# Rows of C and B of a selective scan: spread over the partitions by DMA instead of by TensorE and ScalarE, in a reordered scan

## The chip, the cores and the metric

One core of one Trainium2 chip. The metric is device microseconds of the kernel, median over runs. The engines are TensorE (PE, its weight loads PEld), VectorE (DVE), ScalarE (ACT), GpSimd (POOL) and SyncE (SP), which here only issues DMAs.

## What is computed

A block of three parts over x of 2 sequences x 1024 steps x 128 channels: a Mamba block, attention with a SwiGLU, and an MLP, with norms and residuals. The change is in the Mamba block's selective scan, whose reference is

```
Bp, Cp = ssm_p[..., :16], ssm_p[..., 16:32]      # ssm_p = x_ssm @ x_proj_w.T
delta = softplus(dt_raw @ dt_w.T + dt_b);  A = -exp(A_log)
def step(h, inp):
    dA = exp(d_t[:, :, None] * A)
    h = dA * h + d_t[:, :, None] * B_t[:, None, :] * x_t[:, :, None]
    return h, sum(h * C_t[:, None, :], axis=-1)
y = scan(step) + x * D_skip                       # 256 channels, 16 states
```

The element of B or C for a state and a time step is the same for all channels. With channels on partitions, a row of B or C (one state, 512 steps) has to be on all 128 partitions before it can be multiplied.

## The kernel before, in words

The two sequences (`BATCH`) are done one after the other in a hardware loop (`Fori`) on POOL, ScalarE, VectorE and TensorE; SP's part is written out. Within a sequence 1024 steps are `NC` = 2 chunks of `CT` = 512, and 256 channels are `NH` = 2 halves of 128 partitions. The scan goes over `NPAIR` = 32 pairs k = (chunk, state), chunk k // 16, state k % 16; a pair is two halves.

For pair k: ScalarE writes the two decays exp(delta x -a) to PSUM (L497). The drive delta x u x B is one 128x1024 product, by VectorE from a B row in PSUM (`drive`, L761) or, for the ten pairs in `POOL_PAIRS`, by POOL from a B row in SBUF (`pool_drive`, L346). VectorE runs one `tensor_tensor_scan` for each half (L808). POOL multiplies both states by the C row in SBUF (L360, written to `hc_sb`), and TensorE adds the products up over the states in PSUM with an identity as weights (`sums`, L1059). The last pair's product is VectorE's, from a C row in PSUM (`last_product`, L781).

How rows get to all partitions: x_proj gives B and C on partitions 0 to 31, three times over (96 partitions, `wbc_sb`). They are split in three bf16 parts (`bc1_sb`, `bcrest_sb` by L706, `bc_sb` by L713), and TensorE multiplies `bc_sb` with a selecting matrix of `selbc_sb` (`spread`, L1021), which puts the row on all 128 partitions of a PSUM bank. For VectorE's drives it stays there (banks 0 and 1). For POOL, which reads no PSUM, TensorE writes rows to one bank (`ROW_BANK_S`, function `row`) and ScalarE copies each to SBUF: `store_c_row` (L457, `crow_sb`, 4 slots) and `store_b_row` (L465, `brow_sb`, 2 slots). `row_ready` and `row_stored` alternate on that one bank. On partitions 0 to 31 `bcrest_sb` holds the whole fp32 value of B and C, since `less1` is 0 there.

The order of each engine is written out by hand, by the number k in its loop: TensorE issues the B row of pair k+2, rows for POOL, conv(3) at k = 0, the sums of k-2, and other projections at fixed k; ScalarE the decays, the row stores, tanh and dt pieces at fixed k; VectorE drive k+1, scan k and pieces of gating; POOL drive k+2 where it has one, then product k. All waits are on semaphores (`S[...]`), whose thresholds are `count(name, k)` = turn x number per turn + k. SP waits for the sum ahead of the last norms, loads x for the next turn (L261), then stores the two halves of the output (L264).

`crow_sb` and `pooldrive_sb` are used again as buffers of the MLP (`gelu_sb`) and of attention.

Of the kernel before, what the change touches and what calls it, by code (L numbers as in the profile page):

```python
# [21 lines left out]
POOL_PAIRS = (3, 7, 11, 15, 17, 20, 22, 25, 27, 30)  # L22
# [13 lines left out]
def offsets(cols):  # L36
# [19 lines left out]
    "brep_ready": NPAIR - len(POOL_PAIRS), "row_ready": NPAIR + len(POOL_PAIRS), "row_stored": NPAIR + len(POOL_PAIRS) - 1,  # L56
# [16 lines left out]
def build(nc, x, wts, cst, convw, b2, out):  # L73
# [5 lines left out]
    with ctx:  # L79
# [46 lines left out]
        selbc_sb = sb("selbc_sb", [128, 32, 128], bf16)  # L126
# [8 lines left out]
        NDRV, NPD, NST, NHC, NCROW, NBROW = 4, 4, 12, 6, 4, 2  # L135
# [48 lines left out]
        B_ALONE = 10  # L184
# [21 lines left out]

        def c_row(k):

            return k + pool_pairs(k + 3)

        def b_row(p):
            return c_row(p - 3) + 1
# [26 lines left out]

        def turns(b):  # L240

            return lambda name, k: b * SIGNALS[name] + k
# [27 lines left out]
        def _(pool):  # L270
# [5 lines left out]
            nc.gpsimd.tensor_scalar(wbc_sb[:, :, :, :],  # L276
                                    W("xp").rearrange("p (h n) -> p h n", h=NH)[:, :, 0:32]
                                    .rearrange("p h (a n) -> p h a n", a=1).to_broadcast([128, NH, 3, 32]),
                                    0.5, 1.0, ALU.mult, ALU.mult)
# [8 lines left out]
            for n, scale in ((0, 0.5), (1, 1.0)):  # L288
                last = nc.gpsimd.tensor_scalar(selbc_sb[:, 16 * n:16 * n + 16, :],
                                               C("sel")[:, 16 * n:16 * n + 16].rearrange("p (n a) -> p n a", a=1)  # L290
                                               .to_broadcast([128, 16, 128]), scale, 1.0, ALU.mult, ALU.mult)
# [18 lines left out]
            with pool.Fori(0, BATCH) as b:  # L310
# [59 lines left out]
        def _(act):  # L370
# [24 lines left out]
            with act.Fori(0, BATCH) as b:  # L395
                count = turns(b)
                act.wait_ge(loaded, 32)
                nc.scalar.activation(a_sb[:, :], W("alog"), ACT.Exp).then_inc(S["a_ready"], 1)
# [25 lines left out]
                def bc_part2(c):  # L424
                    act.wait_ge(S["bcrest_ready"], count("bcrest_ready", c + 1))
                    nc.scalar.activation(bc2_sb[0:96, :], bcrest_sb[0:96, :],
# [26 lines left out]
                def store_c_row(k):  # L453
                    act.wait_ge(S["row_ready"], count("row_ready", c_row(k) + 1))
                    if k >= NCROW:
                        act.wait_ge(S["hc_ready"], count("hc_ready", k - NCROW + 1))
                    nc.scalar.activation(crow_sb[:, k % NCROW, :], bank(ROW_BANK_S),  # L457
                                         ACT.Copy).then_inc(S["row_stored"], 1)

                def store_b_row(p):  # L460
                    m = pool_pairs(p)
                    act.wait_ge(S["row_ready"], count("row_ready", b_row(p) + 1))
                    if m >= NBROW:
                        act.wait_ge(S["pooldrive_ready"], count("pooldrive_ready", m - NBROW + 1))
                    nc.scalar.activation(brow_sb[:, m % NBROW, :], bank(ROW_BANK_S),  # L465
                                         ACT.Copy).then_inc(S["row_stored"], 1)

# [18 lines left out]
                act.wait_ge(S["nega_ready"], count("nega_ready", 1))  # L486

                for k in range(NPAIR):
# [23 lines left out]
                    if k == 2:  # L512
                        tanh_x(3)
# [22 lines left out]
                    if k == 24:  # L536
                        act.wait_ge(S["h1_ready"], count("h1_ready", 1))
                        squares(h1_sb[:, 0:CT], 2)
                    if k == 26:
                        rstd(count, 2, 0, bank(MEANSQ[2]))  # L540
                    if k == 29:
                        store_q(0)
                    if k == 30:
# [80 lines left out]
                for u in range(8):  # L624
                    m = u % MM
                    if u == 4:
# [5 lines left out]
                for c in range(NC):  # L632
                    rstd(count, 8 + c, 0)
# [11 lines left out]
        def _(dve):  # L645
# [22 lines left out]
            with dve.Fori(0, BATCH) as b:  # L668
# [35 lines left out]
                def bc_rest(c):  # L704
                    dve.wait_ge(S["bc1_ready"], count("bc1_ready", c + 1))
                    nc.vector.scalar_tensor_tensor(out=bcrest_sb[0:96, :], in0=bc1_sb[0:96, :],  # L706
# [4 lines left out]
                def bc_parts(c):  # L711
                    dve.wait_ge(S["bc2_ready"], count("bc2_ready", c + 1))
                    nc.vector.scalar_tensor_tensor(out=bc_sb[0:96, c, :], in0=bc2_sb[0:96, :],  # L713
                                                   scalar=C("less2")[0:96, :], in1=bcrest_sb[0:96, :],
# [8 lines left out]
                dve.wait_ge(S["a_ready"], count("a_ready", 1))  # L723
                nc.vector.tensor_scalar(nega_sb[:, :], a_sb[:, :], -1.0, None, ALU.mult).then_inc(S["nega_ready"], 1)
# [50 lines left out]
                def last_product(h):  # L775

                    i = 2 * NPAIR - 2 + h
                    dve.wait_ge(S["row_ready"], count("row_ready", c_row(NPAIR - 1) + 1))
# [6 lines left out]
                for k in range(NPAIR):  # L785
# [10 lines left out]
                    for h in range(NH):  # L796
# [15 lines left out]
                        if k == 18:  # L812
                            finish_y(0, h)
                    if k in (1, 3):
                        gate_x(2 + k // 2)
# [8 lines left out]
                    if k == 22:  # L824
                        add_mamba(0)
                    if k == 27:
# [116 lines left out]
                first_norm(count, 16 * b + 32, 8)  # L943
# [23 lines left out]
        def _(pe):  # L967
# [10 lines left out]
            with pe.Fori(0, BATCH) as b:  # L978
# [57 lines left out]
                def row(r, n, c):  # L1036

                    if r >= 1:
                        pe.wait_ge(S["row_stored"], count("row_stored", r))
                    pe.wait_ge(S["bcparts_ready"], count("bcparts_ready", c + 1))  # L1040
                    spread(bank(ROW_BANK_S), n, c).then_inc(S["row_ready"], 1)
# [37 lines left out]
                conv(2)  # L1079
                pe.wait_ge(setup_pool, 3)  # L1080
                pe.wait_ge(S["bcparts_ready"], count("bcparts_ready", 1))
                spread_b(0)
                row(0, NSTATE, 0)
# [21 lines left out]
                for k in range(NPAIR):  # L1105
                    if k + 2 < NPAIR and k + 2 not in POOL_PAIRS:
                        spread_b(k + 2)
                    if k + 3 in POOL_PAIRS:
                        row(b_row(k + 3), (k + 3) % NSTATE, (k + 3) // NSTATE)
                    if k + 1 < NPAIR:  # L1110
                        row(c_row(k + 1), NSTATE + (k + 1) % NSTATE, (k + 1) // NSTATE)
                    if k == 0:
                        conv(3)
                    if k >= 2:
                        sums(k - 2)
                    if k in (7, 26):
                        skip(k // NSTATE)
                    if k == 4:
                        x_proj_dt(1)
                    if k == 5:  # L1120
# [3 lines left out]
                    if k == 20:  # L1124
                        out_proj(0)
                    if k == 24:
                        meansq(count, 2)
                    if k == 28:
                        q_proj(0)
                    if k == 29:  # L1130
                        k_proj(0)
                sums(NPAIR - 2)
# [192 lines left out]
                for c in range(NC):  # L1325
                    meansq(count, 8 + c)
# [77 lines left out]
```

## Time and profile before

| | us |
|---|---|
| median of 3 runs (lowest, highest) | 529.46 (524.67, 529.84) |
| the profiled execution | 529.21 |
| its span in the trace | 527.4 |
| first scan, first to last state | 33.24 to 156.50 |
| second scan | 289.62 to 412.68 |

In the trace times count from the span's start. A window's row gives its length, then busy time and number of instructions of each engine, the granted TensorE clock as a share of full speed, the mean busy share of the 16 DMA engines and what they moved. A timeline row gives start, duration, engine, line, operation, what is written and read, and in brackets the idle time ahead and what ended it.

### The profile page before, as it was taken

The numbers are of one execution on the slowest core, as the hardware profiler recorded it, in microseconds if no ns is written. First come the engines' busy times: TensorE is split into PE (matmuls) and PEld (weight loads), VectorE is DVE, ScalarE is ACT, GpSimd is POOL, SyncE is SP. The second block draws the span as 40 slices with busy tenths as digits, with TensorE's granted clock in tenths as the row PEclk, the third lists the DMA queues.
The fourth block names the chain that finished last, engine by engine and source line by source line (L and its number), as shares of the span: only waits on it lengthen the run. The fifth ranks groups of instructions, "written<-read, shape, count | busy, mean of one in ns | idle before, by whom it ended". The sixth has DMA issues, their size and how long they took to land. (4 is left out here: it accounts for less than half of the span.)

```text
span 527.4 us, 6361 instructions
## 1 busy us (share of the span) xinstructions
PE 422.4 (80%) x1776; PEld 177.9 (34%) x1776; DVE 376.8 (71%) x407; ACT 298.9 (57%) x525; POOL 226.5 (43%) x118
## 2 busy tenths in 40 slices
PE   3757975978998779888965888767989976997985
PEld 1312422323343332333731332222334333332345
DVE  3789799797986666664258879989799667475615
ACT  4557786554751317655734869755566223486482
POOL 3526789997970000001000777999699100000010
PEclk9968999869899999999998789998789999999999
DMA  6000000000000000001010000000000000000011
GB/s 236 0 0 1 2 0 0 1 1 0 0 1 1 1 1 1 1 0 41 2 45 0 1 0 1 0 1 1 1 0 1 2 0 1 1 2 0 1 40 42
DMA packets 1768, 5.69 MB, mean 11 GB/s; under 512 B 320, under 2 KB 320, under 8 KB 1600
## 3 DMA queue, kind: packets, MB, share of 16 engines
q1 hardware_dynamic: 1728, 5.21, 2.7%
q8 instruction: 18, 0.29, 0.2%
q14 instruction: 22, 0.18, 0.1%
HBM read 4.16 MB, written 1.05 MB: 10 GB/s over the span
## 5 line engine op out<-in xcount | busy, mean ns | idle before, releaser
L360 POOL TENSOR_TENSOR hc_sb<-state_sb,crow_sb 128x1024 f32<-128x1024 f32 x62 | 146.9, 2380 | 85.9 <-DVE state_sb L808 81.5
L1059 PE MATMUL ps<-hc_sb,c_sb 128*128 128x512 f32 x256 | 137.0, 663 | 11.8 <-POOL hc_sb L360 8.8
L497 ACT ACTIVATE ps<-delta_sb,nega_sb 128x512 f32<-128x512 f32 x128 | 85.7, 688 | 34.6 <-DVE state_sb L808 27.1
L365 POOL TENSOR_TENSOR delta_sb<-delta_sb,b_sb 128x512 f32<-128x512 f32 x4 | 4.2, 1039 | 185.9 <-DVE delta_sb L941 185.9
L1021 PE MATMUL ps<-bc_sb,selbc_sb 96*128 96x512 bf16 x128 | 47.9, 413 | 43.9 <-ACT brow_sb L465 15.1
L1059 PEld LDWEIGHTS ps<-hc_sb,c_sb 128*128 128x128 f32 x256 | 50.2, 205 | 62.2 <-issue 39.8
L761 DVE TENSOR_TENSOR drive_sb<-du_sb,ps 128x1024 f32<-128x1024 f32 x44 | 53.7, 1220 | 14.2 <-PE ps L1021 10.7
L808 DVE TENSOR_TENSOR_SCAN state_sb<-ps,drive_sb 128x512 f32<-128x512 f32 x48 | 56.0, 1207 | 10.2 <-ACT ps L497 10.2
L808 DVE TENSOR_TENSOR_SCAN state_sb<-ps,carry_sb,drive_sb 128x512 f32<-128x512 f32 x40 | 49.0, 1268 | 0.3
L569 ACT ACTIVATE state_sb<-ps 128x512 f32<-128x512 f32 (+3 forms) x80 | 35.6, 529 | 20.9 <-PE ps L1210 16.5
L346 POOL TENSOR_TENSOR pooldrive_sb<-du_sb,brow_sb 128x1024 f32<-128x1024 f32 x20 | 47.1, 2356 | 0.0
L1021 PEld LDWEIGHTS ps<-bc_sb,selbc_sb 96*128 96x128 bf16 x128 | 12.6, 100 | 98.2 <-ACT crow_sb L457 28.5
L457 ACT ACTIVATE crow_sb<-ps 128x512 f32<-128x512 f32 x62 | 36.2, 584 | 9.8 <-PE ps L1021 9.8
L1161 PE MATMUL ps<-delta_sb,l_sb 32*128 32x512 f32 (+3 forms) x192 | 22.3, 533 | 12.7 <-DVE negmax_sb L846 4.7
L924 DVE TENSOR_TENSOR hc_sb<-hc_sb,state_sb 128x2048 f32<-128x2048 f32 (+3 forms) x14 | 25.7, 1834 | 8.0 <-ACT state_sb L569 7.8
L808 DVE TENSOR_TENSOR_SCAN state_sb<-ps,carry_sb,pooldrive_sb 128x512 f32<-128x512 f32 x24 | 29.4, 1269 | 2.0 <-ACT ps L497 1.0
L846 DVE TENSOR_REDUCE negmax_sb<-ps 128x4 f32<-128x512 f32 (+3 forms) x16 | 23.8, 1488 | 8.9 <-PE ps L1165 8.7
L1200 PE MATMUL ps<-l_sb,delta_sb 32*128 32x512 f32 (+3 forms) x192 | 26.0, 529 | 4.7 <-DVE farmax_sb L846 3.2
L465 ACT ACTIVATE brow_sb<-ps 128x512 f32<-128x512 f32 x20 | 12.0, 598 | 29.5 <-PE ps L1021 29.5
L846 DVE TENSOR_REDUCE farmax_sb<-ps 128x4 f32<-128x2048 f32 x8 | 18.3, 2292 | 12.7 <-PE ps L1161 12.7
L972 PE MATMUL ps<-sq_sb,c_sb 128*128 128x512 f32 x36 | 20.7, 674 | 7.5 <-DMA c_sb<-cst 6.6
L991 PE MATMUL ps<-xn_sb,wconv_sb 128*128 128x512 f32 x48 | 26.7, 708 | 0.0
(174 smaller groups left out, 617.2 us busy)
## 6 DMA issues: line engine op xcount, KB each, us to landing
x_sb<-x SPq DMA_DIRECT2D x3, 512.0 KB, 3.6
w_sb<-wts SPq DMA_DIRECT2D x1, 1365.0 KB, 8.8
out<-out_sb SPq DMA_DIRECT2D x4, 256.0 KB, 2.1
state_sb<-convw SPq DMA_DIRECT2D x1, 512.0 KB, 6.6
c_sb<-cst SPq DMA_DIRECT2D x1, 337.0 KB, 5.4
w_sb<-wts SPq DMA_DIRECT2D x1, 314.5 KB, 5.7
b_sb<-b SPq DMA_DIRECT2D x1, 0.5 KB, 6.3
```

The costliest lines, as they stand in the source:

```text
L346: nc.gpsimd.tensor_tensor(pooldrive_sb[:, slot:slot + 2, :], du_sb[:, p // NSTATE, :, :], twice(brow_sb[:, m % NBROW, :]), ALU.mult).then_ ...
L360: nc.gpsimd.tensor_tensor(hc_sb[:, slot:slot + 2, :], state_sb[:, st:st + 2, :], twice(crow_sb[:, k % NCROW, :]), ALU.mult).then_inc(S["hc ...
L457: nc.scalar.activation(crow_sb[:, k % NCROW, :], bank(ROW_BANK_S), ACT.Copy).then_inc(S["row_stored"], 1)
L497: nc.scalar.activation(decay(2 * k + h), delta_sb[:, c, h, :], ACT.Exp, scale=nega_sb[:, NSTATE * h + n:NSTATE * h + n + 1]).then_inc(S["d ...
L569: nc.scalar.activation(probs(v // 4)[:, h, q0:CT], bank(st_bank(v), q0, CT), ACT.Exp).then_inc(S["probs_ready"], 1)
L761: nc.vector.tensor_tensor(drive_sb[:, slot:slot + 2, :], du_sb[:, k // NSTATE, :, :], twice(bank(b_bank(j))), ALU.mult).then_inc(S["drive_ ...
L808: nc.vector.tensor_tensor_scan(state_sb[:, i % NST, :], decay(i), d, first, ALU.mult, ALU.add).then_inc(S["state_ready"], 1)
L846: nc.vector.tensor_reduce(to, banks(UNIT_BANK[w], HEADS)[:, :, 0:k1 - k0], AX.X, ALU.max, negate=True).then_inc(S["headmax_ready"], 1)
L991: last = mm(bank(IN_BANK[u]), wconv_sb[:, j, 128 * half:128 * half + 128], xn_sb[:, c * CT + j:c * CT + j + CT], start=(j == 0), stop=(j = ...
L1021: return mm(to, selbc_sb[0:96, n, :], bc_sb[0:96, c, :], start=True, stop=True)
L1059: mm(bank(Y_BANK + h), C("ident"), hc_sb[:, (2 * k + h) % NHC, :], start=(k % NSTATE == 0), stop=(k % NSTATE == NSTATE - 1)).then_inc(S["h ...
L1200: mm(bank(st_bank(v), q0, CT), k_sb[rows, j * 128:(j + 1) * 128], q_sb[rows, at], start=True, stop=False)
```

## The change

C rows for pairs 0 to 30 and the B rows of the POOL pairs are no longer made by TensorE and stored by ScalarE. SP issues a DMA for each: the source is one partition of `bcrest_sb` (512 fp32, 2 KB) with a repeat of 128, the destination one slot of `crow_sb` or `brow_sb` on 128 partitions. `bcrest_sb` has a copy for each chunk. The factor 0.5 of the B selection moves into `wbc_sb`, and `selbc_sb` keeps 17 of 32 rows. Each slot has its own semaphore. The C row of the last pair is still TensorE's.

Beside it the order changes: other `POOL_PAIRS` (still ten), POOL's drives three pairs ahead (was two), sums three pairs behind (was two) with 8 product slots (was 6), conv(3) ahead of the loop, several pieces moved by a pair or two. The hardware loops become Python loops, so that thresholds are constants; `a_sb` and `nega_sb` are made once; the last turn no longer prepares a third sequence; SP loads x behind all rows of a turn.

```diff
-POOL_PAIRS = (3, 7, 11, 15, 17, 20, 22, 25, 27, 30)
+POOL_PAIRS = (4, 7, 14, 17, 19, 22, 24, 26, 28, 30)
...
-        bcrest_sb = sb("bcrest_sb", [128, CT])
+        bcrest_sb = sb("bcrest_sb", [128, NC, CT])
...
-        NDRV, NPD, NST, NHC, NCROW, NBROW = 4, 4, 12, 6, 4, 2
+        NDRV, NPD, NST, NHC, NCROW, NBROW = 4, 4, 12, 8, 4, 2
...
-                n = (b + 1) % BATCH
-                sp.wait_ge(S["sum_ready"], NC * (b + 1))
-                sp.dma_start(x_sb[:, :], x[:, n * SEQ:(n + 1) * SEQ]).then_inc(x_loaded, 16)
+                count = turns(b)
+
+                def load_c_row(k):
+
+                    c, n, slot = k // NSTATE, k % NSTATE, k % NCROW
+                    if n == 0:
+                        sp.wait_ge(S["bcrest_ready"], count("bcrest_ready", c + 1))
+                    if k >= NCROW:
+                        sp.wait_ge(S["hc_ready"], count("hc_ready", k - NCROW + 1))
+                    elif b > 0:
+                        sp.wait_ge(S["gelu_ready"], MM * NC * b)
+                    sp.dma_start(crow_sb[:, slot, :],
+                                 bcrest_sb[NSTATE + n:NSTATE + n + 1, c:c + 1, :].to_broadcast([1, 128, CT])
+                                 ).then_inc(S[CROW_LOADED[slot]], 16)
+
+                def load_b_row(p):
+
+                    m = pool_pairs(p)
+                    if p >= NSTATE:
+                        sp.wait_ge(S["bcrest_ready"], count("bcrest_ready", 2))
+                    if m >= NBROW:
+                        sp.wait_ge(S["pooldrive_ready"], count("pooldrive_ready", m - NBROW + 1))
+                    sp.dma_start(brow_sb[:, m % NBROW, :],
+                                 bcrest_sb[p % NSTATE:p % NSTATE + 1, p // NSTATE:p // NSTATE + 1, :]
+                                 .to_broadcast([1, 128, CT])
+                                 ).then_inc(S[BROW_LOADED[m % NBROW]], 16)
+
+                for k in range(NPAIR - 1):
+                    load_c_row(k)
+                    if k + 4 in POOL_PAIRS:
+                        load_b_row(k + 4)
+                if b + 1 < BATCH:
+                    sp.wait_ge(S["sum_ready"], NC * (b + 1))
+                    sp.dma_start(x_sb[:, :], x[:, (b + 1) * SEQ:(b + 2) * SEQ]).then_inc(x_loaded, 16)
...
-            with pool.Fori(0, BATCH) as b:
+            for b in range(BATCH):
...
-                    pool.wait_ge(S["row_stored"], count("row_stored", b_row(p) + 1))
+                    pool.wait_ge(S[BROW_LOADED[m % NBROW]], count(BROW_LOADED[m % NBROW], 16 * (m // NBROW + 1)))
...
-                    if k + 2 in POOL_PAIRS:
-                        pool_drive(k + 2)
+                    if k + 3 in POOL_PAIRS:
+                        pool_drive(k + 3)
                     pool.wait_ge(S["state_ready"], count("state_ready", 2 * k + 2))
-                    pool.wait_ge(S["row_stored"], count("row_stored", c_row(k) + 1))
+                    pool.wait_ge(S[CROW_LOADED[k % NCROW]], count(CROW_LOADED[k % NCROW], 16 * (k // NCROW + 1)))
...
-                    if k < NPAIR - 1:
-                        store_c_row(k)
-                    if k + 3 in POOL_PAIRS:
-                        store_b_row(k + 3)
...
-                dve.wait_ge(S["a_ready"], count("a_ready", 1))
-                nc.vector.tensor_scalar(nega_sb[:, :], a_sb[:, :], -1.0, None, ALU.mult).then_inc(S["nega_ready"], 1)
+                if b == 0:
+                    dve.wait_ge(S["a_ready"], 1)
+                    nc.vector.tensor_scalar(nega_sb[:, :], a_sb[:, :], -1.0, None,
+                                            ALU.mult).then_inc(S["nega_ready"], 1)
...
-                first_norm(count, 16 * b + 32, 8)
+                if b + 1 < BATCH:
+                    first_norm(count, 16 * b + 32, 8)
...
-                    if k + 3 in POOL_PAIRS:
-                        row(b_row(k + 3), (k + 3) % NSTATE, (k + 3) // NSTATE)
-                    if k + 1 < NPAIR:
-                        row(c_row(k + 1), NSTATE + (k + 1) % NSTATE, (k + 1) // NSTATE)
-                    if k == 0:
-                        conv(3)
-                    if k >= 2:
-                        sums(k - 2)
+                    if k == NPAIR - 2:
+                        last_row()
+                    if k >= 3:
+                        sums(k - 3)
...
                 for c in range(NC):
-                    meansq(count, 8 + c)
+                    if b + 1 < BATCH:
+                        meansq(count, 8 + c)
```

## Rows read from the trace of the kernel before

**Rows 1.** The page's part 1: busy us, share of the span, number of instructions.
```profile
PE 422.4 (80%) x1776; PEld 177.9 (34%) x1776; DVE 376.8 (71%) x407; ACT 298.9 (57%) x525; POOL 226.5 (43%) x118
```

**Rows 2.** Busy time by window: ahead of the scan, its start, and both scans.
```profile
24.75:33.24 8.49, 2.05 (x5) 0.26 (x4) 7.65 (x8) 2.45 (x4) 0.00 (x0) 0.84 0.00 0
33.24:45.00 11.76, 10.25 (x18) 3.83 (x18) 9.79 (x10) 9.34 (x17) 8.45 (x4) 0.68 0.00 1
33.24:156.50 123.26, 102.74 (x225) 39.96 (x226) 108.02 (x99) 81.32 (x143) 105.36 (x45) 0.89 0.00 1
289.62:412.68 123.06, 100.75 (x225) 39.15 (x226) 107.93 (x99) 81.48 (x143) 105.30 (x45) 0.90 0.00 1
```

**Rows 3.** VectorE's waits in the first scan: for whom, us, times, longest.
```profile
DVE state_sb L808 <- ACT ps L497: 5.6, 4, 3.2
DVE drive_sb L761 <- PE ps L1021: 5.4, 4, 3.6
DVE state_sb L808 <- POOL pooldrive_sb L346: 2.3, 1, 2.3
```

**Rows 4.** The page's part 5, groups by line: busy us, mean ns, idle before.
```profile
L360 POOL TENSOR_TENSOR hc_sb<-state_sb,crow_sb 128x1024 f32<-128x1024 f32 x62 | 146.9, 2380 | 85.9 <-DVE state_sb L808 81.5
...
L1021 PE MATMUL ps<-bc_sb,selbc_sb 96*128 96x512 bf16 x128 | 47.9, 413 | 43.9 <-ACT brow_sb L465 15.1
...
L761 DVE TENSOR_TENSOR drive_sb<-du_sb,ps 128x1024 f32<-128x1024 f32 x44 | 53.7, 1220 | 14.2 <-PE ps L1021 10.7
...
L457 ACT ACTIVATE crow_sb<-ps 128x512 f32<-128x512 f32 x62 | 36.2, 584 | 9.8 <-PE ps L1021 9.8
...
L465 ACT ACTIVATE brow_sb<-ps 128x512 f32<-128x512 f32 x20 | 12.0, 598 | 29.5 <-PE ps L1021 29.5
```

**Rows 5.** DMAs: by issue (KB, median us to landing), and the store's issue on SP.
```profile
out<-out_sb SPq DMA_DIRECT2D x4, 256.0 KB, 2.1
state_sb<-convw SPq DMA_DIRECT2D x1, 512.0 KB, 6.6
...
L264 SPq DMA_DIRECT2D out<-out_sb x4: 332/338/347, 264.4 to 524.9; - x4
```

**Rows 6.** DMA at work: two stores in 264:271 (packets, MB, share); loads, by window.
```profile
q1 hardware_dynamic: 288, 0.52, 19.9%
...
8.00:10.00 2.00, 2.00 (x3) 0.34 (x1) 1.26 (x4) 1.27 (x2) 1.24 (x3) 1.00 1.03 433
```

**Rows 7.** Timeline: where rows can begin, the first drive, POOL's last product, both batches.
```profile
24.01 0.74 DVE L706 SCALAR_TENSOR_TENSOR bcrest_sb<-bc_sb,c_sb,ps 96x512 f32<-96x512 bf16 x1
30.18 1.22 DVE L761 TENSOR_TENSOR drive_sb<-du_sb,ps 128x1024 f32<-128x1024 f32 x1
153.35 2.36 POOL L360 TENSOR_TENSOR hc_sb<-state_sb,crow_sb 128x1024 f32<-128x1024 f32 x1 [0.99 <-DVE state_sb L808]
280.39 0.74 DVE L706 SCALAR_TENSOR_TENSOR bcrest_sb<-bc_sb,c_sb,ps 96x512 f32<-96x512 bf16 x1
409.53 2.35 POOL L360 TENSOR_TENSOR hc_sb<-state_sb,crow_sb 128x1024 f32<-128x1024 f32 x1 [1.00 <-DVE state_sb L808]
```

**Rows 8.** Timeline at the turn from the first batch to the second.
```profile
267.21 1.12 PE L1073 MATMUL ps<-xn_sb,win_sb 128*128 128x512 f32 x2 [1.83 <-issue]
270.56 0.23 ACT L398 ACTIVATE a_sb<-w_sb 128x32 f32<-128x32 f32 x1 [3.26 <-issue]
270.91 0.18 DVE L724 TENSOR_SCALAR nega_sb<-a_sb 128x32 f32<-128x32 f32 x1 [2.22 <-ACT a_sb L398]
```

**Rows 9.** Timeline of TensorE: conv(2), conv(3), and the means near the end.
```profile
22.00 3.60 PE L991 MATMUL ps<-xn_sb,wconv_sb 128*128 128x512 f32 x8
35.51 6.23 PE L991 MATMUL ps<-xn_sb,wconv_sb 128*128 128x512 f32 x8
510.75 1.88 PE L972 MATMUL ps<-sq_sb,c_sb 128*128 128x512 f32 x4
512.46 1.05 PE L1333 MATMUL ps<-w_sb,crow_sb 128*128 128x128 f32 x8
```

More of the change, by code:

```diff
@@ L238, in twice @@
             return tile.rearrange("p (w t) -> p w t", w=1).to_broadcast([128, 2, CT])
+        CROW_LOADED = ["crow0_loaded", "crow1_loaded", "crow2_loaded", "crow3_loaded"]
+        BROW_LOADED = ["brow0_loaded", "brow1_loaded"]
         def turns(b):
@@ L274, in _ @@
             pool.wait_ge(loaded, 32)
[L276 to L279, printed above, removed]
+            for n, scale in ((0, 0.25), (16, 0.5)):
+                nc.gpsimd.tensor_scalar(wbc_sb[:, :, :, n:n + 16],
+                                        W("xp").rearrange("p (h n) -> p h n", h=NH)[:, :, n:n + 16]
+                                        .rearrange("p h (a n) -> p h a n", a=1).to_broadcast([128, NH, 3, 16]),
+                                        scale, 1.0, ALU.mult, ALU.mult)
             for h in range(NH):
@@ L287, in _ @@
             last.then_inc(setup_pool, 1)
[L288 to L291, printed above, removed]
+            for at, n in ((0, 16), (16, 1)):
+                src = C("sel")[:, 0:16] if at == 0 else C("sel")[:, 31:32]
+                last = nc.gpsimd.tensor_scalar(selbc_sb[:, at:at + n, :],
+                                               src.rearrange("p (n a) -> p n a", a=1)
+                                               .to_broadcast([128, n, 128]), 1.0, 1.0, ALU.mult, ALU.mult)
             last.then_inc(setup_pool, 1)
@@ L394, in _ @@
                 rstd(turns(0), c, 0)
-            with act.Fori(0, BATCH) as b:
+            for b in range(BATCH):
                 count = turns(b)
                 act.wait_ge(loaded, 32)
-                nc.scalar.activation(a_sb[:, :], W("alog"), ACT.Exp).then_inc(S["a_ready"], 1)
+                if b == 0:
+                    nc.scalar.activation(a_sb[:, :], W("alog"), ACT.Exp).then_inc(S["a_ready"], 1)
                 act.preload_act_table_set("exp_and_others")
@@ L451, in log1p @@
                                          bias=C("ones")[:, 0:1]).then_inc(S["log1p_ready"], 1)
[L453 to L466, printed above, removed]
                 def store_q(c):
@@ L535, in _ @@
                         act.preload_act_table_set(LN_EXP)
-                    if k == 24:
+                    if k == 25:
                         act.wait_ge(S["h1_ready"], count("h1_ready", 1))
                         squares(h1_sb[:, 0:CT], 2)
-                    if k == 26:
+                    if k == 27:
                         rstd(count, 2, 0, bank(MEANSQ[2]))
-                    if k == 29:
+                    if k == 30:
                         store_q(0)
-                    if k == 30:
+                    if k == 31:
                         store_k0()
@@ L625, in _ @@
                     m = u % MM
-                    if u == 4:
+                    if u == 4 and b + 1 < BATCH:
                         first_squares(16 * b + 32, 8)
@@ L667, in _ @@
             first_norm(turns(0), 16, 0)
-            with dve.Fori(0, BATCH) as b:
+            for b in range(BATCH):
                 count = turns(b)
@@ L705, in bc_rest @@
                     dve.wait_ge(S["bc1_ready"], count("bc1_ready", c + 1))
-                    nc.vector.scalar_tensor_tensor(out=bcrest_sb[0:96, :], in0=bc1_sb[0:96, :],
+                    nc.vector.scalar_tensor_tensor(out=bcrest_sb[0:96, c, :], in0=bc1_sb[0:96, :],
                                                    scalar=C("less1")[0:96, :],
@@ L811, in _ @@
                             last_product(h)
-                        if k == 18:
+                        if k == 19:
                             finish_y(0, h)
-                    if k in (1, 3):
-                        gate_x(2 + k // 2)
+                    if k in (1, 2):
+                        gate_x(1 + k)
                     if k == 7:
@@ L977, in _ @@
                 meansq(turns(0), c)
-            with pe.Fori(0, BATCH) as b:
+            for b in range(BATCH):
                 count = turns(b)
@@ L1034, in spread_b, with last_row @@
                     spread(bank(b_bank(j)), k % NSTATE, k // NSTATE).then_inc(S["brep_ready"], 1)
[L1036 to L1041, printed above, removed]
+                def last_row():
+                    pe.wait_ge(S["bcparts_ready"], count("bcparts_ready", NC))
+                    spread(bank(ROW_BANK_S), NSTATE, NC - 1).then_inc(S["row_ready"], 1)
                 def skip(c):
@@ L1079, in _ @@
                 conv(2)
+                conv(3)
                 pe.wait_ge(setup_pool, 3)
@@ L1082, in _ @@
                 spread_b(0)
-                row(0, NSTATE, 0)
                 def q_proj(c):
@@ L1123, in _ @@
                         in_proj_z((10, 12, 14, 16).index(k) + 4)
-                    if k == 20:
+                    if k == 21:
                         out_proj(0)
-                    if k == 24:
+                    if k == 25:
                         meansq(count, 2)
-                    if k == 28:
+                    if k == 29:
                         q_proj(0)
-                    if k == 29:
+                    if k == 30:
                         k_proj(0)
+                sums(NPAIR - 3)
                 sums(NPAIR - 2)
```

36 lines of the change are left out of this document (18 added, 18 removed).

## The prediction

> **What bounds the kernel now.** I read first the busy shares: no engine fills the span, TensorE leads with 80% and VectorE has 71% [rows 1]. Then the busy time by stretch: the scans take 123.3 us and 123.1 us of the 527.4 us, and in each VectorE is busy 108.0, POOL 105.4, TensorE 102.7 and ScalarE 81.3 us [rows 2]. The waits inside the first scan say what the remaining 15.2 us of VectorE are: 5.6 us for decays from ScalarE, 5.4 us for a B row from TensorE, 2.3 us for a drive from POOL [rows 3]. So VectorE paces the scan at 123.3 / 32 = 3.85 us a pair, with POOL close behind and short queues of TensorE and ScalarE in between. DMA is idle there (share 0.00).
>
> **What goes.** 62 C rows and 20 B rows for POOL are now a matmul of 413 ns (L1021, 128 of them) and a store of 584 or 598 ns on ScalarE [rows 4]. 82 matmuls are 33.9 us of TensorE, 62 x 584 + 20 x 598 = 48.2 us of ScalarE. One product of C by TensorE stays in each batch (the last pair). None of this engine time is on the path by itself; it is worth what VectorE's waits shrink by, at most 15.2 us a batch.
>
> **What is added.** Each row becomes a DMA on SP's queue: 31 C and 10 B rows a batch, 41 transfers of 128 x 2 KB = 262,144 bytes, all read from one partition. SP issues in order, and each issue takes some 0.34 us [rows 5], 14 us a batch on an otherwise idle queue. Behind a C row that waits for its slot (product k-4) stand the B rows, the next batch's x and the stores; nothing of the latter is due during the scan. The old row order had its wait on TensorE and ScalarE; the new one has it on POOL, where a late row holds every product and drive behind it, then the state slots (scan k waits for product k-6), then VectorE.
>
> **The price of a transfer.** The trace has no DMA that reads one SBUF partition from all engines, so I bound it. From below: the store of `out` is also 128 packets of 2 KB out of SBUF; two of them take 19.9% of 16 engines for 7 us, 22.3 us over 256 packets, 87 ns a packet [rows 6]; on 16 engines that is 8 x 87 ns = 0.70 us, and it lands 2.1 us after issue [rows 5]. From above: VectorE's drive takes in 4 KB of `du` per partition in 1.22 us [rows 4], 3.4 GB/s from one partition; at that rate a row is 78 us. Between them: the loads at full load reach 433 GB/s [rows 6], 27.1 GB/s for each of 16 engines, each busy with other partitions; an engine takes its packets one by one, so this is the most that any row shows one partition giving or taking. At that rate the row is 262,144 / 27.1 = 9.7 us; at the store's 87 ns a packet one by one, 11.1 us.
>
> I take 9.7 us. The reason is what the fast end demands: 41 rows inside the 128.6 us from `bcrest` (24.75) to the last product of POOL (153.35) [rows 7] are 84 GB/s out of one partition, three times what a row shows. Wide transfers are fast here because they use all partitions; this one widens only its destination. The one row against it is the load of `convw`, which reads one 4 KB row of DRAM 128 times and lands 6.6 us after issue behind other loads [rows 5]: a repeated source alone is no obstacle, but it is DRAM.
>
> The Trainium skill has the price that the trace lacks: "SBUF — State Buffer", "Door 1: The DMA port swizzle", gives every partition one of 16 ports for DMA, at about 27 GB/s a port, and a transfer on partitions 0 to 3 measured 27.6 GB/s. By it a row is 262,144 bytes at 27.2 GB/s, 9.6 us, and the total 1068 us, an estimate from that page. No run here shows it yet.
>
> **The sum.** With 9.7 us the queue is the bound: a slot is free again about 2.4 us after its row lands, when POOL's product has read it [rows 4], with up to three C rows and a B row still queued, so rows follow each other without a gap. The first is issued at 24.75, start and completion cost 2.1 + 0.34 - 0.65 = 1.8 us once, and row C30 lands at 24.75 + 1.8 + 41 x 9.7 = 424.3. Product 30, which starts at 153.35 now, starts 271 us later; what follows it (sums, last two products) is as before. In the second batch `bcrest` ends at 281.13 and product 30 starts at 409.53 [rows 7]: 281.13 + 1.8 + 397.7 - 409.53 = +271. Together +542.
>
> Other parts:
> - *Unrolled loops.* At the turn of the batch TensorE sits 1.83 us at "issue", ScalarE 3.26 us, and VectorE waits 2.22 us for `a_sb`, which is now made once [rows 8]. The convolution stands right behind `nega_sb` on VectorE and could start that much earlier, as TensorE's first matmul is done by then: -2.3 us with the issue of `nega_sb` (0 to -3).
> - *No work for a third batch.* In the last batch two means (four matmul records, 510.75 to 512.63) stand on TensorE directly ahead of the last product of the MLP, which starts at 512.46, behind nothing but them [rows 9]: -1.7 us (512.46 less 510.75). Two squares, four log/exp and two norms beside it had slack. The needless load of x goes too.
> - *Order of the scan.* conv(3) moves ahead of the scan. In the loop its 8 matmuls took 6.23 us; conv(2)'s took 3.60 [rows 9]. Placed ahead, TensorE ends it about 29.3 and the first B row 29.9, against the drive's start at 30.18 [rows 7]: hidden with 0.3 us to spare, and if that is gone the scan starts late by as much. Sums one pair later with NHC 8 leave POOL's wait for a free product slot where it was (before k, sums of k-4 are needed, issued one turn later). POOL's drives come one pair earlier, the 2.3 us wait goes. Of VectorE's 15.2 us I would expect 10 back per batch in a scan not held by rows; held by rows it is worth 0, for VectorE then waits anyway. The smaller `selbc` and the scale of `wbc` are setup, 0.
> - *Clock.* TensorE has 2 sums per 12.7 us in such a scan. After the quiet 8.5 us ahead of the scan the granted clock is 0.68 over the next 11.8 us [rows 2], part of it at 1.2 GHz of 2.4, and the same 8 matmuls cost 2.6 us more (6.23 against 3.60) [rows 9]. I charge 3 us where attention starts, twice: +6 (0 to +12).
>
> The profiled execution is 529.2 us (span 527.4 and 1.8 around it), 0.25 us under the median 529.46. 529.2 + 542 - 2.3 - 1.7 + 6 = **1073 us**.
>
> **Rivals.**
> - *A: the rows are hidden.* The partition serves all engines at once. It decides from 128.6 / 41 = 3.1 us a transfer; below it, POOL finds each row ready. Then the engine time counts: -20 (10 of 15.2 us twice) - 2.3 - 1.7 = 505 us, from 495 (all waits) to 525 (none). For it: the store of as many bytes lands in 2.1 us [rows 5] and the loads reach 433 GB/s [rows 6]. Against it: both spread over 128 partitions at both ends. The Trainium skill's "DMA: Bandwidth & Descriptors", "Anatomy of one DMA", would have 2.0 us plus bytes at 436 GB/s, 2.6 us, which is on this side; the store's 2.1 us is near it, for a wide source.
> - *B: halfway.* Reads overlap so that two packets at a time are served: 4.85 us, C30 lands at 24.75 + 1.8 + 198.9 = 225.4, +72 a batch, 529.2 + 144 - 4 = 669 us.
> - *C: a single DMA engine carries each row*, since the source is one partition: 128 x 87 ns = 11.1 us, C30 lands 328 us later, total 529.2 + 656 + 2 = 1187 us. It ends on the same side as the forecast; the profile tells them apart (one engine's share, 6%, against 16 engines held up).
>
> **Chances and range.** The forecast and C, both "one partition gives no more than one engine draws", 0.76 (C 0.10 of it); B 0.05, of which 0.01 comes out within 1%; A 0.19, of which 0.01 within 1%. The chance for A is not smaller because no row shows this source. A measurement of this kernel can tell about 1% from no change. Faster 0.18, same 0.02, slower 0.80. Range 800 to 1210: the top is 11.1 us a row with the clock's worst (1187 + 6 and some), the bottom takes in most of B, 6.4 us a row. The likeliest case's own range is 1040 to 1195.
>
> **What would show it.** In the profile after: a median from issue to landing for `crow_sb` and `brow_sb` of several row times (some 30 us, since they queue), C rows landing 10 us apart; POOL's product idle released by DMA `crow_sb`, some 270 us a batch; busy times of TensorE and ScalarE 34 and 50 us lower; scans of near 390 us. Wrong would be: rows landing under 3.1 us apart and POOL still waiting for VectorE's states (A), or a DMA share of one sixteenth (C). If the DMA share is near 1 with 26 GB/s moved, the engines are held by one source.

## The result, and the profile after

The changed kernel takes 837.31 us (median of 4 runs, 836.95 to 840.55) against 529.25 us (4 runs): ratio 1.5856, 95% interval 1.5771 to 1.5941. Forecast were 1073 us, range 800 to 1210. It is slower, as forecast, and a row out of one partition costs what was forecast; the central number is 236 us too high, because the rows do not stand in one line. The profiled execution took 840.55 us.

The page of the changed kernel, parts 1, 3, 5 and 6:

```profile
span 838.8 us, 4917 instructions
...
PE 487.8 (58%) x1690; PEld 193.5 (23%) x1690; DVE 374.1 (45%) x404; ACT 255.7 (30%) x436; POOL 224.4 (27%) x119
...
q1 hardware_dynamic: 13392, 26.19, 58.6%
...
L1074 PE MATMUL ps<-hc_sb,c_sb 128*128 128x512 f32 x256 | 214.5, 988 | 284.1 <-POOL hc_sb L391 284.0
L391 POOL TENSOR_TENSOR hc_sb<-state_sb,crow_sb 128x1024 f32<-128x1024 f32 x62 | 145.3, 2343 | 363.8 <-DMA crow_sb<-bcrest_sb 157.6
...
L1038 PE MATMUL ps<-bc_sb,selbc_sb 96*128 96x512 bf16 x46 | 22.4, 488 | 19.6 <-DVE drive_sb L777 19.6
...
crow_sb<-bcrest_sb SPq DMA_DIRECT2D x62, 256.0 KB, 22.7
brow_sb<-bcrest_sb SPq DMA_DIRECT2D x20, 256.0 KB, 20.3
```

The busy times of VectorE, ScalarE and POOL are no larger than before [rows 1]. POOL's 62 products cost what they did (2343 ns, before 2380 [rows 4]), but the engine now sits idle 363.8 us ahead of them, where it sat 85.9. A row lands a median 22.7 us after its issue. So no engine has more to do; all wait for rows.

The windows: both stretches from `bcrest` to product 30, then three gaps between products of C and the end of the scan (columns as in [rows 2]; last the share of the 16 DMA engines and GB/s):

```profile
26.75:307.80 281.05, 130.34 (x187) 45.47 (x185) 115.98 (x106) 64.12 (x106) 102.93 (x44) 0.67 0.85 38
438.00:719.50 281.50, 131.52 (x189) 46.39 (x188) 115.62 (x107) 64.35 (x107) 102.86 (x44) 0.67 0.85 38
81.90:91.60 9.70, 3.79 (x5) 1.33 (x5) 3.46 (x4) 0.69 (x1) 2.34 (x1) 0.68 0.91 27
91.60:101.40 9.80, 5.76 (x9) 2.27 (x9) 2.21 (x4) 2.62 (x4) 2.34 (x1) 0.68 0.89 27
101.40:107.60 6.20, 3.46 (x5) 0.98 (x5) 2.18 (x3) 1.51 (x3) 2.34 (x1) 0.76 0.85 52
307.80:340.00 32.20, 25.70 (x143) 11.55 (x142) 14.30 (x14) 5.80 (x10) 2.34 (x1) 0.82 0.00 1
```

Two rates stand here: gaps of 9.7 and 9.8 us in which 27 GB/s were moved, and one of 6.2 us with 52 GB/s. The mean over a scan is 38 GB/s, between the two. All DMA engines are shown 85 to 91% busy at both rates, so their busy share does not tell how much they move. A reading, tested below: they are held up by something of which two rows can sometimes have two.

Timeline of POOL (C4 to C9), then the last product of each batch, which answers to [rows 7]:

```profile
81.92 2.34 POOL L391 TENSOR_TENSOR hc_sb<-state_sb,crow_sb 128x1024 f32<-128x1024 f32 x1 [7.90 <-issue]
91.64 2.34 POOL L391 TENSOR_TENSOR hc_sb<-state_sb,crow_sb 128x1024 f32<-128x1024 f32 x1 [7.38 <-DVE state_sb L824]
101.42 2.34 POOL L391 TENSOR_TENSOR hc_sb<-state_sb,crow_sb 128x1024 f32<-128x1024 f32 x1 [7.44 <-issue]
107.60 2.34 POOL L391 TENSOR_TENSOR hc_sb<-state_sb,crow_sb 128x1024 f32<-128x1024 f32 x1 [3.84 <-DMA crow_sb<-bcrest_sb]
117.53 2.34 POOL L391 TENSOR_TENSOR hc_sb<-state_sb,crow_sb 128x1024 f32<-128x1024 f32 x1 [7.59 <-issue]
...
307.84 2.34 POOL L391 TENSOR_TENSOR hc_sb<-state_sb,crow_sb 128x1024 f32<-128x1024 f32 x1 [3.45 <-issue]
...
719.54 2.34 POOL L391 TENSOR_TENSOR hc_sb<-state_sb,crow_sb 128x1024 f32<-128x1024 f32 x1 [2.52 <-issue]
```

The idle times before the products are all alike, yet one is put down to DMA and the next to "issue" or to VectorE. A product has two waits, for its row and for its states, and the view names one. The regular step of 9.8 us with the 27 GB/s beside it tells more than the releaser's name.

The queue that issues the rows, SP, from its first C row:

```profile
26.75 0.55 SPq L268 DMA_DIRECT2D crow_sb<-bcrest_sb  x1
27.35 0.60 SPq L279 DMA_DIRECT2D brow_sb<-bcrest_sb  x1
27.99 23.03 SPq L268 DMA_DIRECT2D crow_sb<-bcrest_sb  x3
51.06 9.74 SPq L279 DMA_DIRECT2D brow_sb<-bcrest_sb  x1
```

An issue that cost 0.34 us [rows 5] now takes up to 9.8 us. The first two take 0.55 and 0.60 us, the ones behind them about as long as a row: the instruction itself seems to be held until a row ahead of it has gone.

### The profile page after: what moved, and what is told of

It reads as the page before. It is cut to its first block and busy times, and to the rows that moved or that the text cites. A ratio compares the mean times of both kernels' runs of the same rounds, so it can differ in the third digit from the quotient of the medians.

```text
span 838.8 us, 4917 instructions
## 1 busy us (share of the span) xinstructions
PE 487.8 (58%) x1690; PEld 193.5 (23%) x1690; DVE 374.1 (45%) x404; ACT 255.7 (30%) x436; POOL 224.4 (27%) x119
## 3 DMA queue, kind: packets, MB, share of 16 engines
q1 hardware_dynamic: 13392, 26.19, 58.6%
## 5 line engine op out<-in xcount | busy, mean ns | idle before, releaser
L1074 PE MATMUL ps<-hc_sb,c_sb 128*128 128x512 f32 x256 | 214.5, 988 | 284.1 <-POOL hc_sb L391 284.0
L391 POOL TENSOR_TENSOR hc_sb<-state_sb,crow_sb 128x1024 f32<-128x1024 f32 x62 | 145.3, 2343 | 363.8 <-DMA crow_sb<-bcrest_sb 157.6
L1074 PEld LDWEIGHTS ps<-hc_sb,c_sb 128*128 128x128 f32 x256 | 69.3, 297 | 407.8 <-POOL hc_sb L391 347.2
L824 DVE TENSOR_TENSOR_SCAN state_sb<-ps,drive_sb 128x512 f32<-128x512 f32 x52 | 60.3, 1205 | 0.2 <-issue 0.2
L824 DVE TENSOR_TENSOR_SCAN state_sb<-ps,carry_sb,pooldrive_sb 128x512 f32<-128x512 f32 x28 | 34.6, 1271 | 53.8 <-POOL pooldrive_sb L377 53.8
L824 DVE TENSOR_TENSOR_SCAN state_sb<-ps,carry_sb,drive_sb 128x512 f32<-128x512 f32 x36 | 44.0, 1264 | 2.5 <-ACT ps L514 2.4
L1038 PE MATMUL ps<-bc_sb,selbc_sb 96*128 96x512 bf16 x46 | 22.4, 488 | 19.6 <-DVE drive_sb L777 19.6
L448 ACT ACTIVATE zs_sb<-ps 128x512 f32<-128x512 f32 x8 | 4.8, 597 | 83.1 <-PE ps L1019 83.1
L783 DVE TENSOR_TENSOR dt_sb<-zs_sb,ps 128x512 f32<-128x512 f32 x8 | 5.4, 674 | 51.2 <-PE ps L1074 51.2
L1008 PE MATMUL ps<-xn_sb,wconv_sb 128*128 128x512 f32 x48 | 22.4, 618 | 0.0
L709 DVE SCALAR_TENSOR_TENSOR zs_sb<-zs_sb,ps 128x512 f32<-128x512 f32 x8 | 5.4, 677 | 34.4 <-ACT zs_sb L448 34.3
## 6 DMA issues: line engine op xcount, KB each, us to landing
crow_sb<-bcrest_sb SPq DMA_DIRECT2D x62, 256.0 KB, 22.7
```

The source lines that it names most:

```text
L391: nc.gpsimd.tensor_tensor(hc_sb[:, slot:slot + 2, :], state_sb[:, st:st + 2, :], twice(crow_sb[:, k % NCROW, :]), ALU.mult).then_inc(S["hc ...
L824: nc.vector.tensor_tensor_scan(state_sb[:, i % NST, :], decay(i), d, first, ALU.mult, ALU.add).then_inc(S["state_ready"], 1)
L1008: last = mm(bank(IN_BANK[u]), wconv_sb[:, j, 128 * half:128 * half + 128], xn_sb[:, c * CT + j:c * CT + j + CT], start=(j == 0), stop=(j = ...
L1074: mm(bank(Y_BANK + h), C("ident"), hc_sb[:, (2 * k + h) % NHC, :], start=(k % NSTATE == 0), stop=(k % NSTATE == NSTATE - 1)).then_inc(S["h ...
```

## The experiments

Several of these kernels compute with wrong or old rows; their work and their bytes are the same unless rows are left out.

**A theory from the pattern of four.** C row n lies on partition 16 + n of `bcrest`, B row n on partition n. Where no B row stands between (C4 to C8), the steps are 9.7, 9.8, 6.2 and 9.9 us; elsewhere B rows break the pattern and single steps run from 3.5 to 17 us, but from C4 (81.92) to C28 (292.26) it is 35.1 us for every four rows, where four times 9.75 are 39. Theory P: partitions fall into groups, and one group gives all DMA engines together a single stream of 27 GB/s, 9.75 us a row; rows of different groups overlap. The Trainium skill, "SBUF — State Buffer", "Door 1: The DMA port swizzle", has such groups: four neighbours and their fellows 32 above share a port, those 64 above do not. Theory Q: each row costs the same wherever it lies, 281 / 41 = 6.9 us. The first four kernels ran on one chip beside a run of 529.83 us, one time each.

**All rows from one partition**

```diff
-bcrest_sb[NSTATE + n:NSTATE + n + 1, c:c + 1, :]
+bcrest_sb[NSTATE:NSTATE + 1, c:c + 1, :]
...
-bcrest_sb[p % NSTATE:p % NSTATE + 1, p // NSTATE:p // NSTATE + 1, :]
+bcrest_sb[NSTATE:NSTATE + 1, p // NSTATE:p // NSTATE + 1, :]
```

> All 41 rows of a batch are read from partition 16 (so the products use one wrong row, same work and bytes). Theory P: partitions come in groups, and a group gives all engines together one stream of 27 GB/s, 9.75 us a row, while rows of different groups overlap. Then nothing overlaps any more: 41 x 9.75 = 400 us from 26.8, product 30 near 429 instead of 307.8, +121 us a batch, about 1080 us. Rival Q: a row costs its 6.9 us in the queue wherever it comes from: 837 us as the changed kernel.

Measured: 1078.13 us. Its timeline of POOL, three C rows and a B row, then product 30:

```profile
57.91 2.34 POOL L391 TENSOR_TENSOR hc_sb<-state_sb,crow_sb 128x1024 f32<-128x1024 f32 x1 [7.57 <-DMA crow_sb<-bcrest_sb]
67.63 2.34 POOL L391 TENSOR_TENSOR hc_sb<-state_sb,crow_sb 128x1024 f32<-128x1024 f32 x1 [7.38 <-DMA crow_sb<-bcrest_sb]
77.41 2.34 POOL L391 TENSOR_TENSOR hc_sb<-state_sb,crow_sb 128x1024 f32<-128x1024 f32 x1 [7.44 <-DMA crow_sb<-bcrest_sb]
87.13 2.34 POOL L377 TENSOR_TENSOR pooldrive_sb<-du_sb,brow_sb 128x1024 f32<-128x1024 f32 x1 [7.38 <-DMA brow_sb<-bcrest_sb]
...
429.18 2.34 POOL L391 TENSOR_TENSOR hc_sb<-state_sb,crow_sb 128x1024 f32<-128x1024 f32 x1 [2.87 <-issue]
```

Its window from 60 to 120 us:

```profile
60.00:120.00 60.00, 25.60 (x35) 9.19 (x36) 15.09 (x14) 11.59 (x19) 14.28 (x7) 0.64 0.90 27
```

Now each of these steps, of B as well as C, is 9.72 to 9.78 us, at 27 GB/s, and product 30 starts at 429.18 us (429 expected). This is the kernel that the forecast had computed: 41 rows in sequence, 1073 forecast and 1078 measured. Q (837) is out.

**Only the C rows from one partition**

```diff
-bcrest_sb[NSTATE + n:NSTATE + n + 1, c:c + 1, :]
+bcrest_sb[NSTATE:NSTATE + 1, c:c + 1, :]
```

> Only the C rows are read from partition 16, B rows as in the changed kernel. P: B rows overlap with C rows and cost nothing, C rows have no change of group any more: 31 x 9.75 = 302 us from 26.8, product 30 near 330, +22 us a batch, about 880 us. Q: 837 us.

Measured: 891.56 us. The 20 B rows lie in other groups again, and that takes off 186.6 us, 9.3 us for each B row, nearly the whole price of a row. So a B row beside C rows is nearly free. What is left to 837, 54 us, is by theory P the overlap where one run of four C rows meets the next: seven such places in a batch, 3.9 us each.

**C rows in turn from partitions 16 and 48, and from 16 and 80**

```diff
-bcrest_sb[NSTATE + n:NSTATE + n + 1, c:c + 1, :]
+bcrest_sb[NSTATE + 32 * (k % 2):NSTATE + 32 * (k % 2) + 1, c:c + 1, :]
```

The other kernel has 64 in the place of the first 32 and of the second.

> C rows are read in turn from partitions 16 and 48 (values of the wrong row; 48 holds a rest of the same form). Rival R: the limit is each partition's own, so two partitions in turn overlap: about 5 us a row, 600 to 720 us. P with the groups of the Trainium skill's page SBUF — State Buffer, where partition p and p+32 have one port: no overlap, 880 us as with one partition.

> C rows are read in turn from partitions 16 and 80. P with that page's groups, where p+64 has another port: two streams at once, 4.9 us a row if the queue keeps two rows in flight, product 30 near 180 to 230, 580 to 690 us. R: the same as the run with 16 and 48. Q: 837 us.

Measured: 888.82 and 686.91 us. The same window with one partition for C, with +32 and with +64:

```profile
60.00:120.00 60.00, 28.20 (x42) 9.74 (x40) 19.30 (x19) 11.03 (x19) 16.90 (x7) 0.71 0.88 32
```

```profile
60.00:120.00 60.00, 28.73 (x40) 10.27 (x38) 21.50 (x21) 11.26 (x20) 17.03 (x8) 0.64 0.89 32
```

```profile
60.00:120.00 60.00, 35.85 (x63) 13.22 (x61) 36.26 (x34) 19.49 (x36) 38.25 (x17) 0.77 0.85 54
```

With a partner 32 away nothing is gained over the same partition (888.82 and 891.56 us); with one 64 away 54 GB/s are moved in this window instead of 32, twice the 27 GB/s of one partition. So the limit belongs to a group, not to a partition, and for these two pairs the groups are as the Trainium skill has them; that four neighbours are one group rests on the step pattern above and on the next run.

**Successive rows from different groups.** States are taken in the order 0, 4, 8, 12, 1, 5, ..., and nothing is left out: each C row is in another group than the one before. This kernel, the first with DRAM, the first with rows left out and the unrolled one below ran on one chip, beside 528.17 us; the second with DRAM, the second with rows left out and order alone ran beside 529.38 us.

```diff
+STATE = [4 * (n % 4) + n // 4 for n in range(NSTATE)]
-c, n, slot = k // NSTATE, k % NSTATE, k % NCROW
+c, n, slot = k // NSTATE, STATE[k % NSTATE], k % NCROW
...
-scale=nega_sb[:, NSTATE * h + n:NSTATE * h + n + 1]
+scale=nega_sb[:, NSTATE * h + STATE[n]:NSTATE * h + STATE[n] + 1]
...
```

The B rows, by DMA or by TensorE, go by `STATE` likewise.

> The 16 states are taken in the order 0, 4, 8, 12, 1, 5, ... so that rows that follow each other come from four groups of partitions; nothing else is changed. P: streams of several groups at once. With two rows in flight as when 16 and 80 take turns (687 us) about 680 us; if the queue keeps three or four in flight down to 2.5 to 3.3 us a row and 510 to 560 us. I take 640. R (each partition has its own limit, the group nothing to do with it): 837 us.

Measured: 676.58 us (675.3 to 677.66), ratio 1.2836, interval 1.2757 to 1.2916: 161 us less than the changed kernel by order alone. The 640 us that the expectation took are missed; its number for two rows in flight, 680, is met. SP's queue in it:

```profile
47.51 4.67 SPq L280 DMA_DIRECT2D brow_sb<-bcrest_sb  x1
52.23 33.69 SPq L269 DMA_DIRECT2D crow_sb<-bcrest_sb  x7
85.97 4.67 SPq L280 DMA_DIRECT2D brow_sb<-bcrest_sb  x1
```

A row each 4.7 us, at 56 GB/s between 60 and 200 us: the rate of two streams, not four, though four groups are at hand. Missing slots are not the reason, for SP goes from one held issue to the next (47.51 + 4.67 = 52.18, and so on) without a wait between them. That only some two rows' packets are at work at once is read from the rate; why two was not settled.

**Rows stored once to DRAM, then spread from there**

```diff
+keep = nc.dram_tensor("keep", (BATCH * NC * 2 * NSTATE, CT), fp32, kind="Internal").ap()
...
+sp.dma_start(keep[at(c):at(c) + 2 * NSTATE, :], bcrest_sb[0:2 * NSTATE, c, :]).then_inc(kept, 16)
+sp.wait_ge(kept, 16 * (NC * b + c + 1))
...
-bcrest_sb[NSTATE + n:NSTATE + n + 1, c:c + 1, :].to_broadcast([1, 128, CT])
+keep[at(c) + NSTATE + n:at(c) + NSTATE + n + 1, :].to_broadcast([128, CT])
```

The B rows likewise. The store of 64 KB stands ahead of C rows 0 and 13 of a batch.

> Rows 0 to 31 of bcrest of a chunk are stored to DRAM once (64 KB, some 2 us), and each row is then read from there 128 times; waits of SP for the stores are added. P: the SBUF source was the limit, DRAM has it not: rows land within 4 us, never late, 505 to 515 us. Rival: a source that is read 128 times is slow wherever it lies: over 600 us.

Measured: 506.28 us (504.0 to 507.96), ratio 0.9586, interval 0.9517 to 0.9655; once more with 5 rounds:

> The DRAM version once more, beside the order alone: 506 us; against it the ratio tells what rows by DMA are worth when the source is not the limit.

Measured: 504.17 us (beside 529.38), ratio 0.9532, interval 0.9507 to 0.9558. This is the best version: faster than the kernel before and than the changed one. The first one's page (queue and issues):

```profile
q1 hardware_dynamic: 13584, 26.45, 17.5%
...
crow_sb<-keep SPq DMA_DIRECT2D x62, 256.0 KB, 3.2
brow_sb<-keep SPq DMA_DIRECT2D x20, 256.0 KB, 4.4
```

and the window of its first scan:

```profile
34.81:143.20 108.39, 81.22 (x170) 31.51 (x171) 106.54 (x99) 60.07 (x100) 102.17 (x44) 0.89 0.30 88
```

The same bytes to the same places by the same queue land in 3.2 us instead of 22.7, with the DMA engines busy 17.5% of the span instead of 58.6%. And VectorE is busy 106.54 of 108.39 us in the scan, where it was 108.02 of 123.26 [rows 2]: its 15 us of waits a batch are nearly gone.

**35 of the 41 rows of a batch left out,** in the changed kernel and in the one with DRAM:

```diff
-load_c_row(k)
-if k + 4 in POOL_PAIRS:
+if k < NCROW:
+    load_c_row(k)
+if k + 4 in POOL_PAIRS and pool_pairs(k + 4) < NBROW:
...
```

POOL's waits for rows are lowered to match, so that it waits for the first row of each slot and batch only.

> Only the first four C rows and two B rows of a batch are loaded; the other 35 are left out and POOL uses what lies in the slots. What is left is the changed kernel with rows at no cost. My rival A put it at 505 us (495 to 525).

Measured: 544.17 us (541.16 to 545.64), ratio 1.0328. Missed by 39 us. Its timeline of POOL:

```profile
36.33 2.35 POOL L392 TENSOR_TENSOR hc_sb<-state_sb,crow_sb 128x1024 f32<-128x1024 f32 x1 [18.31 <-DMA crow_sb<-bcrest_sb]
...
62.60 2.34 POOL L392 TENSOR_TENSOR hc_sb<-state_sb,crow_sb 128x1024 f32<-128x1024 f32 x1 [7.38 <-DMA crow_sb<-bcrest_sb]
66.32 2.34 POOL L392 TENSOR_TENSOR hc_sb<-state_sb,crow_sb 128x1024 f32<-128x1024 f32 x1 [1.38 <-DMA crow_sb<-bcrest_sb]
...
72.13 9.74 POOL L392 TENSOR_TENSOR hc_sb<-state_sb,crow_sb 128x1024 f32<-128x1024 f32 x4
```

The expectation had forgotten that the four C rows kept are themselves one group: C3's product starts at 66.3 us, where it is at 47.6 in the DRAM version. That is 18.7 us a batch, 37.5 in all, nearly the whole miss. From 72 us on POOL waits for no row in this batch.

> The DRAM version with 35 of the 41 rows of a batch left out (POOL uses what lies in the slots): 506 us if the transfers are wholly hidden; less by what they cost if not. It replaces the run in which the first six rows, all from one partition group but two, were themselves late.

Measured: 506.07 us, ratio 0.9575, interval 0.9543 to 0.9606, against 504.17 us with all rows. The intervals overlap. So in the DRAM version the remaining transfers cost nothing that can be measured.

**The other parts, without any row by DMA.** Three kernels:

```diff
-with pe.Fori(0, BATCH) as b:
+for b in range(BATCH):
```

on each of the four compute engines, alone (loops only); the same with `a_sb` and `nega_sb` made once and no work for a third batch (unrolled); and the whole change, the new order included, with the rows still made by TensorE and copied by ScalarE (order alone).

> The kernel before with its four hardware loops written as Python loops and nothing else changed: a_sb is made twice and a third batch is prepared. The unrolled kernel without that work came to 516.7 us where my terms gave 525.3. If my terms for that work are right (-1.7 at the end, most of -2.3 at the turn), the missing 8 us belong to the loops themselves and this one is near 519 to 521 us. If it is the work left out that was undervalued, this one is at 525 us or more.

> The kernel before with Python loops, a_sb and nega_sb made once and no work for a third batch; scan and rows as before. By my terms -2.3 at the turn and -1.7 at the end: 525.3 us. If unrolling itself costs (instructions no longer fetched from a loop) 530 or more.

> The changed kernel with its order, its loops and its slots, but rows made by TensorE and copied by ScalarE as before. Run beside the DRAM version. If relief of TensorE and ScalarE is what the DRAM version gains on the unrolled kernel of before, this one stays at 513 to 517 us. If the order alone does it (POOL then runs without a gap), it reaches 504 to 508 us, and the rows by DMA are worth nothing.

Measured: loops only 518.66 us (517.64 to 520.6), ratio 0.9823, interval 0.9798 to 0.9848; unrolled 516.66 us, ratio 0.9798, interval 0.9721 to 0.9875; order alone 516.55 us, ratio 0.9756, interval 0.9726 to 0.9786. All three are clear of no change. The unrolled kernel misses its 525.3 us by 8.6. The page and both scans of loops only:

```profile
span 517.9 us, 5235 instructions
```

```profile
36.08:154.46 118.38, 95.23 (x225) 36.80 (x226) 107.93 (x99) 81.48 (x143) 105.44 (x45) 0.95 0.00 1
286.43:403.86 117.43, 96.60 (x225) 37.47 (x226) 107.96 (x99) 81.42 (x143) 105.41 (x45) 0.94 0.00 0
```

Python loops alone take the kernel before from 528.01 us (beside it) to 518.66, -9.4 us. The gain lies in the scans, which take 118.4 and 117.4 us where they took 123.3 and 123.1 [rows 2]; the first starts 2.8 us later. The intervals of loops only and unrolled overlap, and so do those of unrolled and order alone: neither the work left out nor the new order shows a gain of its own. Together they do, 518.66 to 516.55 us, with intervals that don't overlap: some 2 us. The loops had 6361 instructions in the trace, the unrolled code 5235, with the work of the engines unchanged. The granted clock in the scans is 0.94 to 0.95, where it was 0.89 to 0.90 [rows 2], a mean between the levels of 1.2 and 2.4 GHz in each case. That the missing instructions are those that set registers for waits in a loop is argued, not shown, and what part the clock has is open.

## Why the prediction was right or wrong

- **The bound and the price of a row: right.** 9.7 us forecast, 9.72 to 9.78 measured when all rows come from one partition, at 27 GB/s, as much as one DMA engine drew in the loads. All engines are held at once, as "What would show it" had it (share near 1 with 26 GB/s); the share of one sixteenth of rival C is not there.
- **The step that failed: "rows follow each other without a gap", 41 x 9.7 us.** That takes all 41 rows to stand in one line. But rows on different partitions need not share what limits them. Only the 31 C rows are nearly in one line; the 10 B rows cost next to nothing (0.4 us each, 9.75 less 9.3); and neighbouring runs of four overlap by 3.3 us on average (31 rows of 9.75 less the 281.05 - 1.8 = 279.3 us measured, over seven places; 3.6 where a step is 6.2 instead of 9.8). Product 30 starts at 307.84, 281 us after `bcrest`, where 128.6 us went before: +152.5 a batch, not +271. The prediction had even cited the section of the Trainium skill with 16 ports ("SBUF — State Buffer", "Door 1: The DMA port swizzle"), took the 27 GB/s from it and left out on which ports the rows lie. "41 rows out of one partition" was wrong on the face of the diff: the source index runs with n. With 31 rows of 9.75 us less seven overlaps of 3.6 us, 277 us, C30 would have landed at 24.75 + 1.8 + 277 = 303.6, +150 a batch, and the same sum gives 529.2 + 300 - 4 + 6 = 831 us; the overlap is measured, though, and was not to be had beforehand.
- **The range: met by its width.** 837 us is 6.9 us for each of 41 rows, and no mechanism of the prediction gives that. It lies outside the likeliest case's own range, 1040 to 1195, and inside 800 to 1210 only by a lower end of 6.4 us a row, which was said to take in most of B; but B's own sum is 669, far below it.
- **Clock, +6 (3 where attention starts, twice): right, slightly more.** The eight sums behind product 30 took 6.67 us instead of 3.70, and from product 30 to the first matmul of the MLP it is 96.33 and 95.22 us against 92.19 both times before: +4.1 and +3.0. The sums account for 3.0 of it; that all of the rest is the clock is not shown. The lines, of before and of after:

```profile
155.76 3.70 PE L1059 MATMUL ps<-hc_sb,c_sb 128*128 128x512 f32 x8 [0.16 <-POOL hc_sb L360]
```

```profile
310.24 6.67 PE L1074 MATMUL ps<-hc_sb,c_sb 128*128 128x512 f32 x8 [2.01 <-POOL hc_sb L391]
```

- **Turn of the batch, -2.3: right.** From the first output store's issue (422.88) to VectorE's convolution (427.23) are 4.35 us; before they were 6.68 (264.35 to 271.03). **End, -1.7: right** by the second layer of the MLP, which starts (823.79) as the first one ends.

```profile
422.88 0.35 SPq L293 DMA_DIRECT2D out<-out_sb  x1
```

```profile
427.23 0.80 DVE L692 TENSOR_SCALAR e_sb<-ps,w_sb 128x512 f32<-128x512 f32 x1
```

- **Loops and left-out work, -4 together: right here, too small in a scan that is not held.** There the loops alone are worth -9.4 us, in the scans, and with the left-out work it is 516.66 us, 8.6 below the 525.3 of my terms. I had priced the turn, where the trace showed "issue", and nothing in the scans; rows that come late leave no room for that gain in the changed kernel.
- **Engine time removed, 34 us of TensorE and 48 us of ScalarE.** ScalarE's busy time fell by 43.2. TensorE's rose by 65.4: the row matmuls fell from 47.9 to 22.4, but 256 sums went from 663 to 988 ns under a mean granted clock of 0.67 of 2.4 GHz, where it was 0.89 in the scans; before, TensorE was busy 102.7 of 123.3 us there, now 130 of 281. "34 us lower" was wrong as a sign to look for; a starved TensorE is slow as well as idle.
- **Other signs, by the failed step too small.** Scans near 390 us: 254 us from first to last state (35.00 to 289.04). Rows landing some 30 us after issue: 22.7. Some 270 us a batch of POOL's idle time ahead of products: 182.
- **A slip that changes nothing.** The 1.8 us for start and completion take off 0.65 us where the price of the store was 0.70.
- **Rival A (505 us) did not happen here, but its number did:** with rows that cost nothing the kernel takes 504.17 to 506.28 us. That number came from 20 us for VectorE's waits; measured are 12 us from order alone (516.55), by the rows gone from TensorE and ScalarE, and 9.4 us by the loops. The scans gain more than the 12 us: 108.4 us with DRAM against 118.4 with loops only. Some 5 us a batch of it are lost again between the scan's end and the MLP (142.70 to 236.71 in the second DRAM run, 156.50 to 245.54 before); why was not looked into. As to A itself, its condition, under 3.1 us a transfer, is met in rate by a source in DRAM (88 GB/s in the scan, 3.0 us a row). **Rival B (669)**, two at a time, is near what two streams give: 686.91 and 676.58 us.

So a gain like the one of rival A is there, about 24 us (9.4 loops, 2 left-out work and order together, 12 rows off TensorE and ScalarE), and some 333 us (837.31 less 504.17) come from where the rows are read.

The terms as measured close the profiled execution: 529.2 + 152.5 + 153.1 (product 30 in each batch) + 7.2 (behind it, mostly the clock) - 2.3 - 1.7 = 838.0, and `bcrest` ends 2.0 us later in this execution (26.73 against 24.75): 840.0 of 840.55 us.

## What to carry to other kernels

Before spreading one SBUF row to all partitions by DMA, ask which group of partitions each source row lies in: the 128 partitions at the destination did not help here (27 GB/s), and successive rows out of one group stand in a line. If rows are used often, store them once to DRAM (a small store of 1.6 us here) and spread them from there. And look in the code's source index for what shares a limit before multiplying a right price by the number of transfers.

## What the hardware showed that was not expected

- An SBUF source on one partition: 27 GB/s for all 16 engines together, with all engines shown busy (share 0.85 to 0.91).
- The issuing instruction is held behind slow rows: up to 9.8 us in the changed kernel, 4.67 us with two streams; with a DRAM source it takes 0.32 us.
- A 2 KB row of DRAM read 128 times lands in 3.2 us (median); a repeated source by itself is no obstacle.
- The hardware loops of two turns on four engines cost 9.4 us of 528 us.
